# Spreading five of eight lifted logit chunks over the partitions with TensorE instead of DMA, in a two-layer graph network

**Profiler page.** One profiled execution on the slowest core, in us unless ns is written; L12 is line 12 of the kernel. 1 busy time (PEld: TensorE's weight loads), 2 busy tenths in 40 slices (PEclk: granted clock), 3 DMA queues, 4 the chain that ended last, 5 costly groups with the idle time before them and its releaser, 6 DMA issues.

```text
span 597.4 us, 7438 instructions
## 1 busy us (share of the span) xinstructions
PE 545.9 (91%) x2425; PEld 355.8 (60%) x2425; DVE 418.6 (70%) x744; ACT 214.3 (36%) x283; POOL 172.4 (29%) x163
## 2 busy tenths in 40 slices
PE   3999999999999998996399996898889999989996
PEld 2888888444444443432245454775657888868885
DVE  6999632588798789693986887666665276976234
ACT  3523434899455521000101192022524163224200
POOL 4014140477655735643473500000000001121000
PEclk9999999999999999899599995669997999989999
DMA  8956891899999999999799980040000656104002
GB/s 329 388 221 211 273 379 75 293 410 410 411 411 415 410 407 414 411 410 410 258 394 407 410 328 36 25 155 2 2 2 21 261 179 208 36 1 140 1 35 106
DMA packets 43492, 144.81 MB, mean 242 GB/s; under 512 B 5536, under 2 KB 5728, under 8 KB 43456
## 3 DMA queue, kind: packets, MB, share of 16 engines
q1 hardware_dynamic: 22000, 69.22, 31.0%
q0 software_dynamic: 19136, 69.22, 29.8%
q10 hardware_dynamic: 2320, 5.90, 2.6%
HBM read 131.70 MB, written 12.62 MB: 242 GB/s over the span
## 4 chain that ended last, share of the span: by engine, by line
PE 67%; DVE 16%; DMA 7%; issue 5%; POOL 1%; DVEq 1%; ACT 1%; ACTq 0%
PE banks L1089 23%; PE banks L1109 18%; PE banks L1251 7%; PE banks L1184 6%; DVE masked L796 4%; PE banks L1155 4%; PE banks L1268 4%; PE banks L1202 3%; DMA lift<-lift_row 3%; DVE rows L774 3%; DMA rows<-table,ids_i 2%; DVE rows L775 2%; DMA lift_row<-liftT 2%; DVE stats L676 1%; PE banks L1218 1%
## 5 line engine op out<-in xcount | busy, mean ns | idle before, releaser
L448 POOL DMA_INDIRECT rows<-table,ids_i x124 | 139.7, 1126 | 142.5 <-DVE rows L775 57.3
L1109 PE MATMUL banks<-w_raw,fT_raw 128*128 128x512 f32 x384 | 168.3, 599 | 7.6 <-DMA w_raw<-in_L_gnn_W_hn_dram 4.3
L1109 PEld LDWEIGHTS banks<-w_raw,fT_raw 128*128 128x128 f32 x384 | 73.0, 191 | 102.2 <-issue 89.4
L774 DVE TENSOR_TENSOR rows<-rows 128x1024 f32<-128x1024 f32 x62 | 75.7, 1222 | 35.3 <-DMA rows<-table,ids_i 27.8
L1089 PE MATMUL banks<-w_hi,fT_hi 128*128 128x512 f32 x200 | 78.1, 391 | 0.0
L686 DVE TENSOR_TENSOR w_lo<-w_raw,w_hi 128x1024 fp32r<-128x1024 f32 x40 | 48.3, 1224 | 42.2 <-ACT w_hi L497 37.1
L1089 PE MATMUL banks<-w_lo,fT_hi 128*128 128x512 f32 x200 | 77.8, 389 | 0.0
L1089 PE MATMUL banks<-w_hi,fT_lo 128*128 128x512 f32 x200 | 77.8, 389 | 0.0
L775 DVE SCALAR_TENSOR_TENSOR rows<-rows,wa_rep 128x1024 f32<-128x1024 f32 x62 | 75.9, 1225 | 2.1
L497 ACT ACTIVATE w_hi<-w_raw 128x1024 fp32r<-128x1024 f32 x40 | 41.7, 1056 | 78.3 <-PE banks L1089 63.8
L566 ACT ACTIVATE pick_src<-node_all,ids_f 128x512 f16<-128x512 f16 x64 | 42.7, 714 | 68.9 <-issue 34.5
(11 more groups left out here) (165 smaller groups left out, 643.7 us busy)
## 6 DMA issues: line engine op xcount, KB each, us to landing
w_raw<-in_L_gnn_W_ho_dram SPq DMA_DIRECT2D x16, 512.0 KB
table<-stage SPq DMA_DIRECT2D x32, 256.0 KB
w_raw<-in_L_gnn_W_oo_dram SPq DMA_DIRECT2D x16, 512.0 KB
w_raw<-in_L_gnn_W_on_dram SPq DMA_DIRECT2D x16, 512.0 KB
w_raw<-in_L_gnn_W_hn_dram SPq DMA_DIRECT2D x16, 512.0 KB
w_raw<-in_L_gnn_W_hh_dram SPq DMA_DIRECT2D x16, 512.0 KB
w_raw<-in_L_gnn_W_dram SPq DMA_DIRECT2D x8, 512.0 KB
lift<-lift_row ACTq DMA_DIRECT2D x7, 512.0 KB
```

The source lines that it names most:

```text
L448: pool.indirect_dma_start(out=rows[:, slot, side, :], out_offset=None, in_=table[kind][side], in_offset=bass.IndirectOffsetOnAxis(ap=ids_i ...
L774: step(dve.tensor_tensor(rows[:, r, 0, :], rows[:, r, 0, :], rows[:, r, 1, :], ALU.add))
L1109: ins = pe.matmul(bank[j][:, :], fT_raw[:, k, m * P:(m + 1) * P], w_raw[:, c % SLOTS, n * H:(n + 1) * H], start=(k == 0), stop=(k == K - 1))
```

**Old kernel.**

| what | value |
|---|---|
| median of 3 runs | 601.23 us (596.1 to 601.38) |
| the profiled execution, own time | 599.89 us |
| its span in the trace | 597.4 us |
| PE busy | 545.9 us (91%) |
| DVE busy | 418.6 us (70%) |
| ACT busy | 214.3 us (36%) |
| POOL busy | 172.4 us (29%) |
| moved by DMA | 144.81 MB, mean 242 GB/s |
| shares of the chain that ended last | PE 67%, DVE 16%, DMA 7%, issue 5% |
| mean granted TensorE clock | 0.945 |

**Task.**

```python
feat = jnp.concatenate([n_f[edge_src], n_f[edge_dst]], axis=1)
e_hh = jax.nn.relu(feat[:E_HH] @ W_hh + b_hh)
e_oo = jax.nn.relu(feat[E_HH:E_HH + E_OO] @ W_oo + b_oo)
e_ho = jax.nn.relu(feat[E_HH + E_OO:] @ W_ho + b_ho)
e_f = jnp.concatenate([e_hh, e_oo, e_ho], axis=0)
logit = (e_f @ W_a + b_a)[:, 0]
m = jax.lax.stop_gradient(jax.ops.segment_max(logit, edge_dst, num_segments=N))
ex = jnp.exp(logit - m[edge_dst])
den = jax.ops.segment_sum(ex, edge_dst, num_segments=N)
alpha = ex / den[edge_dst]
z_f = jax.ops.segment_sum(alpha[:, None] * n_f[edge_src], edge_dst, num_segments=N)
nf2 = jnp.concatenate([n_f, z_f], axis=1)
```

**Patch.** Lifts 2 to 6 are no longer transposed and sent through HBM. For each, PE multiplies, tile by tile, a column of `lifted` broadcast along its free axis with the identity, and leaves the 1024 values on all partitions in two banks that are free at that point; `chunk_max` reads the banks. Lifts 0, 1 and 7 go by DMA as before. Three of the maxima stand one pass earlier in DVE's order, and PE waits for maxima where it needs their banks.

```diff
--- before.py
+++ after.py
@@ -226,7 +226,7 @@
         h_pre = sem("h_pre"); h_ready = sem("h_ready"); hT_ready = sem("hT_ready")
         fT_hi_done = sem("fT_hi_done"); fT_lo_done = sem("fT_lo_done")
         member_done = sem("member_done"); count_done = sem("count_done"); edge_done = sem("edge_done")
-        lift_ready = sem("lift_ready"); lift_out = sem("lift_out"); last_out = sem("last_out"); lift_in = sem("lift_in"); max_done = sem("max_done")
+        lift_ready = sem("lift_ready"); lift_out = sem("lift_out"); last_out = sem("last_out"); lift_in = sem("lift_in"); lift_full = sem("lift_full"); max_done = sem("max_done")
         head_made = sem("head_made"); tail_made = sem("tail_made"); span_ready = sem("span_ready"); span_full = sem("span_full"); span_out = sem("span_out"); folded = sem("folded"); deg_done = sem("deg_done"); src_made = sem("src_made"); own_act = sem("act_step");
         sums_out = sem("sums_out"); rows_summed = sem("rows_summed"); rows_kept = sem("rows_kept"); rows_out = [sem(f"rows_out{r}") for r in range(2)]; wsum_in = sem("wsum_in"); den_in = sem("den_in"); den_kept = sem("den_kept"); rden_ready = sem("rden_ready"); fdst_ready = sem("fdst_ready"); adjwT_ready = sem("adjwT_ready")
         wsum_ready = sem("wsum_ready"); wdeg_ready = sem("wdeg_ready"); fac_ready = sem("fac_ready")
@@ -279,9 +279,12 @@
                 n = 46 + 16 * (c - 51) // 12
             EDGES_BY[c] = n
         LIFT_AFTER = (24, 28, 33, 38, 43, 53, 59)
-        SEND_AFTER = (25, 29, 34, 39, 44, 54, 60)
-        FETCH_AFTER = (26, 30, 35, 40, 45, 55, 61)
-        MAX_AFTER = (27, 32, 37, 42, 47, 57, 62)
+        SEND_AFTER = (25, 29)
+        FETCH_AFTER = (26, 30)
+        MAX_AFTER = (27, 32, 36, 41, 46, 57, 62)
+
+
+        BY_PE = {2: (C_TOP, 0), 3: (C_TOP + 5, 0), 4: (C_TOP + K + 5, 2), 5: (C_HH + 9, 6), 6: (C_HH + 13, 4)}
         LAST_MAX, ME_PE, ME_DVE, PARTS, EXP = 3, 3, 5, 7, 3
         FIRST_SRC, EARLY_SRC = 17, 3 * T // 8
         SRC_PAIRS = [*range(T // 4, T // 2), *range(T // 8, T // 4), *range(T // 8)]
@@ -781,19 +784,31 @@
                 if c == NC - 1:
                     dve.wait_ge(hh_logits, TILE_HH)
                 step(dve.tensor_scalar(lb[:, a:z], logit[:, a:z], ba_rep[:, 0:1], None, ALU.add))
-                step(dve.tensor_scalar(lifted[:, c % 2, 0:CT], lb[:, a:z], BIG, None, ALU.add))
-                if c >= 2:
-                    dve.wait_ge(lift_out, 16 * 4 * (c - 1))
+                if c - 2 in BY_PE:
+                    dve.wait_ge(lift_full, c - 3)
+                ins = dve.tensor_scalar(lifted[:, c % 2, 0:CT], lb[:, a:z], BIG, None, ALU.add)
+                if c in BY_PE:
+                    ins.then_inc(lift_ready, 1)
+                    return
+                step(ins)
+                if c == NC - 1:
+                    dve.wait_ge(lift_out, 16 * 4 * 2)
                 dve.transpose(liftT[:, c % 2, :], lifted[:, c % 2, :]).then_inc(lift_ready, 1)
 
             def chunk_max(c):
 
-                dve.wait_ge(lift_in, 16 * (c + 1))
+                if c in BY_PE:
+                    dve.wait_ge(lift_full, c - 1)
+                    b0 = BY_PE[c][1]
+                    lifts_of = banks[:, b0 * H:(b0 + 2) * H]
+                else:
+                    dve.wait_ge(lift_in, 16 * (c + 1 if c < 2 else 3))
+                    lifts_of = lift[:, :]
                 for b in range(B):
                     if c or b:
 
                         dve.wait_ge(max_done, B * c + b)
-                    dve.tensor_tensor_reduce(masked[:, :], lift[:, :], member[:, b, c * CE:(c + 1) * CE], 1.0 / MARK, 0.0,
+                    dve.tensor_tensor_reduce(masked[:, :], lifts_of, member[:, b, c * CE:(c + 1) * CE], 1.0 / MARK, 0.0,
                                              ALU.mult, ALU.max, cmax[:, b, c:c + 1]).then_inc(max_done, 1)
 
             def evacuate(u):
@@ -1099,6 +1114,26 @@
             for k in range(K):
                 chunk(K + k, k, k % 4, ALL, 0)
 
+            def spread_lifts(after):
+
+                for c in BY_PE:
+                    if BY_PE[c][0] == after:
+                        pe.wait_ge(lift_ready, c + 1)
+                        if c == 2:
+                            for j in range(2):
+                                pe.wait_ge(evac, 8 * UNITS - 8 + j + 1)
+                        elif c == 3:
+                            pe.wait_ge(max_done, B * 3)
+                        elif c == 4:
+                            pe.wait_ge(evac, 8 * UNITS + 2)
+                        else:
+                            pe.wait_ge(hh_raw_done, K)
+                        b0 = BY_PE[c][1]
+                        for t in range(CT):
+                            ins = pe.matmul(bank[b0 + t // 4][:, t % 4 * P:(t % 4 + 1) * P],
+                                            lifted[:, c % 2, t:t + 1].broadcast_to([P, P]), ident[:, :], start=True, stop=True)
+                        ins.then_inc(lift_full, 1)
+
             def raw_chunk(c, k, banks, evac_wait=8 * UNITS - 8):
 
                 pe.wait_ge(w_in[c % SLOTS], 16 * (c // SLOTS + 1))
@@ -1118,8 +1153,11 @@
                     raw_chunk(u * K + k, k, ALL, u * 8 - 8)
             for k in range(K):
                 raw_chunk(C_TOP + k, k, range(2, 8))
+                spread_lifts(C_TOP + k)
+            pe.wait_ge(max_done, B * 4)
             for k in range(K):
                 raw_chunk(C_TOP + K + k, k, range(2))
+                spread_lifts(C_TOP + K + k)
 
             def transpose_edges(side):
 
@@ -1144,6 +1182,7 @@
 
             transpose_edges(0)
             pe.wait_ge(evac, 8 * UNITS + 8)
+            pe.wait_ge(max_done, B * 5)
             for k in range(2 * K):
                 if k == K - 2:
                     transpose_edges(1)
@@ -1157,6 +1196,7 @@
                     if k == 2 * K - 1 and j < 2 * TILE_HH - 1:
                         ins.then_inc(bank_done, 1)
                 ins.then_inc(chunk_used, 1)
+                spread_lifts(c)
 
             def degrees(tiles, opens=False, closes=False):
 
@@ -1221,7 +1261,9 @@
 
             pe.wait_ge(hh_raw_done, K)
             pe.wait_ge(src_made, EARLY_SRC)
+            pe.wait_ge(max_done, B * 6)
             degrees(range(T // 4, T), opens=True)
+            pe.wait_ge(max_done, B * 7)
             pe.wait_ge(src_made, T // 2)
             for n in range(2 * SPANS):
                 add_span(n)
```

**Estimate beforehand.** The forecast took DVE's arrival at h_edge, on the chain, to set the time: 13.1 us of new wait for spread 5, about 4.5 us back, so about 8.5 us added to 601.2 gives about 609.5 us, range 600 to 615.

**Outcome.** Run time went up by 0.77%.

| | before | after |
|---|---|---|
| median | 597.94 us (20 runs, 594.28 to 601.82) | 603.31 us (20 runs, 601.37 to 607.17) |
| the profiled execution, own time | 599.89 us | 604.29 us |
| its span | 597.4 us | 602.3 us |
| PE busy | 545.9 us | 555.5 us |
| moved by DMA | 144.81 MB | 142.16 MB |

The ratio is 1.0077, 95% interval 1.0056 to 1.0098: the change makes the kernel slower by about 4.6 us (0.0077 x 597.94; the two medians lie 5.4 us apart). The forecast was 609.5 us, 8.3 us above the 601.23 us that was known then; the direction held, the size was nearly twice what came.

What follows compares the result with a forecast made beforehand.

Steps and rivals of the forecast that it cites:

- PE should start the W_hh chunks near 296 us, give or take 2: Start of the W_hh chunks on PE: claimed unchanged, near 296 us within 2, despite DVE's waits for spreads 2 and 3.
- The step that sized a spread at 2.5 us: Each lift's eight f32 products of 128 columns on PE: estimated 2.5 us, so 12.5 us for five.
- spread 5 ends at 336.3 us, 13.1 us of new wait: W_hh stage: spread 5, behind chunk 57, ends at 336.3 us; DVE, there at 323.17 us before, waits 13.1 us.
- about 4.5 us come back: Four tiles after lift 5's maximum: gathered rows land during DVE's wait, so about 4.5 us of row waits are saved.
- The sum: Whole kernel: 601.2 us before plus about 8.5 us of DVE lateness at h_edge gives about 609.5 us.
- PE's own 5 us of spreads fit into that lateness: Up to the first span: PE's 5 us of spreads fit within DVE's lateness of about 8.5 us.
- The way to the other side: W_hh chunks start about 6 us sooner, DVE's wait mostly hidden, end near 594 us; faster by over 1% had 0.08.

**Why the forecast had the direction right and the size wrong.**

**The main cause.** The change is slower because the spread of lift 5 stands behind chunk 57 in PE's order, and PE takes its matmuls in that order. DVE, ready at 316.4 us, could begin that maximum only at 334.37 us, where it had begun at 323.17 us before the change, with the lift by DMA. That put DVE 6.0 us late (366.06 against 360.05 us) at h_edge, its work on the results of the W_hh chunks, and from there on the products of the 40-node spans follow. With that spread alone moved ahead by three chunks, to behind chunk 54, the kernel took 598.34 us, level with the kernel before (ratio 0.9999, interval 0.9966 to 1.0033), with the same products on PE. And with no product added, all lifts by DMA and only this one maximum held until chunk 57 was done, the kernel before became 12 us slower (611.44 us, 1.0217). The spread's operand had been ready since 298.5 us and its two banks since 319.6 us, when ScalarE had emptied them, yet it began at 332.38 us, behind the four chunks ahead of it. The Trainium skill, page "TensorE: Matmul & The Clock Gate", part 3 on packing small matmuls, calls matmuls "strict FIFO, no reordering"; the trace agrees, with this start at 332.38 us.

**PE's added work is not the cause.** With spreads 5 and 6 both moved ahead the kernel kept all the added matmuls and took 595.39 us (0.9934). With only lifts 2 to 4 on PE, 3.6 us less of that work, it took 595.30 us (0.9947). Had that work been the cause, the former would have gained nothing on the changed kernel's 603.31 us, and the latter would have lost 2.8 us against the kernel before. It isn't free everywhere: with every spread issued twice the kernel took 612.59 us, 9.3 us more than the changed one for 8.9 us of products. The trace shows 6.2 of them at h_edge and 3.3 behind it, where no spread stands and the granted clock was lower. Where DVE waits for a spread, its length counts.

**The step "PE should start the W_hh chunks near 296 us, give or take 2" failed.** They began at 293.29 us, 2.8 us sooner, and this is the largest error of the sum. I had seen that three lifts would now be waited for, but had not added up DVE's waits: 14.5 us before (9.69 for a lift, 4.8 for rows), 11.2 after (9.3 for two spreads, 1.0 ahead of a third, 0.9 for rows). The waits of spreads 2 and 3 took the place of waits for gathered rows instead of coming on top. With lifts 2 to 4 alone by PE, and their maxima one pass earlier as in the changed kernel, the chunks started at 292.14 us and the kernel was 3.2 us faster by its ratio (0.9947). Of the 2.8 us only 1.3 were left six chunks on: these 48 matmul records took 23.78 us instead of 22.28. PE began them at a granted clock of 0.50 (1.2 GHz) in both kernels, and in both it rose to 1.00 (2.4 GHz) only near 299 us, so the whole of the earlier start was spent at the lower clock.

**The step that sized a spread at 2.5 us** was too high: a spread shifts the next chunk by 1.79 us. Per product of 128 columns that is 0.22 us; the row it was scaled from, four products of 40 columns in 1.18 us, is 0.3 us each, while later ones in the same trace took 0.82 us for four, 0.2 each. It had been read where the granted clock was just rising, from 0.50 at 369 to 370 us to 1.00 at 371: the span product of six records before it took 2.81 us and the next 1.49.

**The step "spread 5 ends at 336.3 us, 13.1 us of new wait"** was right in kind. DVE could begin at 334.37 us, 11.2 us later than before. That is 1.9 us less than forecast: 2.8 for the earlier start of W_hh and 0.5 for the shorter spread (1.99 us from its begin to DVE's), less the 1.5 us by which the first 48 records took longer. The wait itself was 17.92 us, as DVE came 6.7 us sooner than before; that earlier arrival the step did not have, and it changes nothing at the end of the wait.

**The step "about 4.5 us come back"** held in size: from the maximum of lift 5 to h_edge took 31.7 us instead of 36.9, so 5.2 came back, 4.3 of them waits for gathered rows. The reason given was incomplete. When the kernel before was made to wait at the same place with all lifts by DMA and nothing added, it took 611.44 us (1.0217), 12 us slower rather than 5: DVE then waited 5.14 us for the DMA of lift 6. Two things give the 5.2 us back, rows that land during the wait and a lift 6 that is ready in PSUM.

**The sum.** Forecast: 13.1 - 4.5, or about 8.5 us at h_edge, and the same at the end. Measured: 11.2 - 5.2 = 6.0 us at h_edge, 4.9 us in the profiled spans and 4.6 us by the ratio. So the time lay inside the range of 600 to 615 us, but not where most of the chances stood: slower by over 1% had 0.66, and it was slower by 0.77%. A part of the distance from 609.5 to 603.31 us is not the change's: the forecast stood on 601.23 us, the median of 3 runs of the kernel before, and that of 20 was 597.94. The 1.1 us between h_edge and the end is mostly 1.6 us in the second layer's features, where the profile of before had a granted clock of 0.91 and that of after 1.00. I draw no effect of the change from it, as the profile with all spreads doubled had 0.91 again.

**The step "PE's own 5 us of spreads fit into that lateness"** held: after the last chunk PE still idled 4.49 us for DVE before the first span.

**Reading PSUM instead of SBUF** had no term in the sum, and none was due: the maxima from `banks` took 1224 ns on average, those from `lift` before 1226. The Trainium skill, page "VectorE: DVE Perf Modes", section "Why PSUM operands drop a tier", says that an fp32 operand in PSUM is held to 1x; the trace shows no difference from SBUF for this 1024-element pass.

**The way to the other side** was named: an earlier start of W_hh by 6 us and a wait that stays hidden. The start came 2.8 us earlier, and it was the wait that was not hidden. Once the spreads had been moved so that this wait fell to 7.96 us, the kernel did end at 595.39 us.

**What to carry to other kernels.**

Work moved from a DMA queue to a busy in-order engine costs its place, not only its length: find when the consumer wants it, and put it behind the last piece that ends before that. Here three chunks decided between a loss of 0.8% and none. Before pricing a new wait, add up all the waits that the consumer already has on both sides of it, as they replace each other.

**What the runs showed of the hardware that I had not expected.**

The same 75 records of f32 products near the end of the second layer's features took 18.90 us in the profile of before and 17.30 us in that of after. The windows of these stretches (columns: length; busy time and count of PE, PE's loads, DVE, ACT, POOL; granted clock; DMA share; GB/s), before and after:

```profile
530.00:549.00 19.00, 18.70 (x75) 15.36 (x76) 14.09 (x22) 8.90 (x12) 3.85 (x2) 0.91 0.32 110
```

```profile
536.00:554.00 18.00, 17.58 (x78) 14.20 (x77) 14.66 (x23) 8.95 (x12) 3.84 (x2) 1.00 0.36 117
```

In both, PE had just idled 1.94 us for DVE's x, and had run at 1.00 in the 9 us before these windows. Then the granted clock of before was 0.77, 0.50 and 0.88 in the three slices of 2 us from 530 to 536 us, and 1.00 behind them; that of after stayed at 1.00 throughout. Part of the stretch thus ran at the lower clock (1.2 GHz) in one and none in the other, with the same work ahead of it. Of the seven kernels profiled here, two took 17.3 us for these records (the changed one and that with lifts 2 to 4 only) and five took 18.9. Each was profiled once, so it is not shown whether a kernel's own executions differ in this. The 1.6 us are a third of the effect under study, and it is the comparison of 20 runs each that carries the 0.8%, not the two profiles.
